# A two-layer mixer and attention tower on one core: the first step of the mixing phase written out, its loads regrouped

## What was changed

There is no longer one semaphore for 11 constant loads: the identity and the three layernorm rows (4 loads) have one, the score weights, `nreg` and the mask (7 loads) another. The three loads of the output weight go from ScalarE's queue to SyncE's, behind the constants and ahead of the later images of `x`, with a semaphore for each of the two tiles. VectorE, not GpSimd, subtracts the low part `LO`. Step 0 is written out on every engine: VectorE begins the first image's layernorm without waiting for the second group of constants, the second group's convolution (run 1, images 2 and 3) is finished between the row maxima of step 0, image 2's pointwise product and layernorms come after it, and run 2 is spread over steps 0, 1 and 2, run 3 over steps 3 to 5. GpSimd normalises image 0 before the powers of image 2, and the `wte` pieces start in step 1 with the two that don't accumulate, one step later than before.

```diff
@@ -130,7 +130,8 @@
         quad1_in = sem("quad1_in")
         rest_in = sem("rest_in")
         ff_in = sem("ff_in")
-        w_in = sem("w_in")
+        ln_in = sem("ln_in")
+        w_in = [sem(f"w_in{i}") for i in range(2)]
         wte_in = [sem(f"wte_in{a}") for a in range(NACC)]
         halo_set = sem("halo_set")
         s_cleared = sem("s_cleared")
@@ -185,12 +186,12 @@
         wte_v = io["wte"][0:WPIECE * L * WR, :].rearrange("(n p r) d -> n p (r d)", p=L, r=WR)
 
         WO_ROWS = ([(0, 128, 0)], [(128, 192, 0), (128, 192, 64)])
-        WO_LOADS = 3
+        WO_LOADS = (1, 2)
         raw = [g[0][:, :], g[1][:, :]]
         POOL_IMAGES = 16
         PIECES = 2
         HALF_HEADS = ((0, (0, 2 * HG)), (64, (HG, 2 * HG)))
-        FIRST_LOADS = 11
+        LN_LOADS, FIRST_LOADS = 4, 7
 
 
         def conv_done(k):
@@ -218,10 +219,10 @@
             sp.dma_start(taps[:], io["dw_w"].rearrange("(c p) k -> p c k", c=2)).then_inc(conv_in, 16)
             sp.dma_start(pw[0:DC], io["pw_w"].rearrange("(c p) e -> p c e", c=2)).then_inc(pw_in, 16)
             sp.dma_start(pw[DC:DC + 1, 0, :], io["pw_b"]).then_inc(pw_in, 16)
-            sp.dma_start(ident[:], io["ident"]).then_inc(first_in, 16)
-            sp.dma_start(ln_g[:], io["ln_g"].to_broadcast([L, D])).then_inc(first_in, 16)
-            sp.dma_start(ln_b[:], io["ln_b"].to_broadcast([L, D])).then_inc(first_in, 16)
-            sp.dma_start(ln_w[:], io["ln_w"].to_broadcast([L, D])).then_inc(first_in, 16)
+            sp.dma_start(ident[:], io["ident"]).then_inc(ln_in, 16)
+            sp.dma_start(ln_g[:], io["ln_g"].to_broadcast([L, D])).then_inc(ln_in, 16)
+            sp.dma_start(ln_b[:], io["ln_b"].to_broadcast([L, D])).then_inc(ln_in, 16)
+            sp.dma_start(ln_w[:], io["ln_w"].to_broadcast([L, D])).then_inc(ln_in, 16)
             sp.dma_start(wqk[:, 0, :], io["w_qk"][0:L]).then_inc(first_in, 16)
             for at, heads in HALF_HEADS:
                 for i, lo in enumerate(heads):
@@ -229,6 +230,9 @@
                                  io["w_qk"][L:D, lo:lo + HG]).then_inc(first_in, 16)
             sp.dma_start(nreg[:], io["nreg"]).then_inc(first_in, 16)
             sp.dma_start(mask[:], io["mask"]).then_inc(first_in, 16)
+            for i, parts in enumerate(WO_ROWS):
+                for lo, hi, at in parts:
+                    sp.dma_start(raw[i][at:at + hi - lo], wo_v[lo:hi]).then_inc(w_in[i], 16)
             for c in range(2):
                 sp.dma_start(x_pad[:, c, QUAD:2 * QUAD, HALO:HALO + L], x_v[:, c, QUAD:2 * QUAD]).then_inc(quad1_in, 16)
             for c in range(2):
@@ -242,8 +246,11 @@
         @block.gpsimd
         def _(pool):
             def wte_piece(n):
-                pool.wait_ge(wte_in[n % NACC], 16 * (n // NACC))
-                pool.dma_start(wte_acc[:, n % NACC], wte_v[n], accum_op=ALU.add).then_inc(wte_in[n % NACC], 16)
+                if n >= NACC:
+                    pool.wait_ge(wte_in[n % NACC], 16 * (n // NACC))
+                    pool.dma_start(wte_acc[:, n % NACC], wte_v[n], accum_op=ALU.add).then_inc(wte_in[n % NACC], 16)
+                else:
+                    pool.dma_start(wte_acc[:, n], wte_v[n]).then_inc(wte_in[n], 16)
 
             def rstd_1(k, q):
                 pool.wait_ge(ln1_stats, k + 1)
@@ -283,14 +290,13 @@
             pool.wait_ge(wqk_sq, 2)
             scale_1(0, 0)
             rstd_2(1, 1)
-            pool.wait_ge(w_hi, 1)
-            nc.gpsimd.tensor_tensor(w3[:, LO, :], raw[0], f32(w3[:, HI, :]), ALU.subtract).then_inc(w_lo, 1)
+            scale_1(1, 1)
+            normalise(0, 0)
+            rstd_1(2, 0)
+            rstd_2(2, 0)
             pool.wait_ge(rest_in, 32)
-            for n in range(NACC):
-                pool.dma_start(wte_acc[:, n], wte_v[n]).then_inc(wte_in[n], 16)
-            for k in range(B):
-                pieces = range(NACC + PIECES * (k - 1), min(NACC + PIECES * k, WPIECE)) if k > 0 else ()
-                step(k, k % 2, pieces, k + 2 < B, k + 1 < B)
+            for k in range(1, B):
+                step(k, k % 2, range(PIECES * (k - 1), min(PIECES * k, WPIECE)), k + 2 < B, k + 1 < B)
             pool.wait_ge(fix_ready, 1)
             pool.wait_ge(h_added, POOL_IMAGES)
             nc.gpsimd.tensor_tensor(h[:, 0:POOL_IMAGES, :], h[:, 0:POOL_IMAGES, :],
@@ -382,12 +388,15 @@
                     add_to_h(k - 2)
                 for j in range(3):
                     if k == 1:
-                        convolve(2, 6 + 2 * j, 8 + 2 * j)
-                    elif k > 1 and run <= NQUAD:
+                        convolve(2, 2 + 2 * j, 4 + 2 * j)
+                    elif k == 2 and j < 2:
+                        convolve(2, 8 + 2 * j, 10 + 2 * j)
+                    elif run == 3 and part > 0:
+                        at = 4 * (part - 1) + j
+                        convolve(3, at, at + (2 if j == 2 else 1))
+                    elif 3 < run <= NQUAD:
                         convolve(run, 3 * part + j, 3 * part + j + 1)
                     row_max(k, q, j)
-                    if k == 0:
-                        convolve(2, 2 * j, 2 * j + 2)
                 if ahead1:
                     low_part(k + 1, 1 - q)
                 if ahead2:
@@ -408,32 +417,48 @@
             nc.vector.memset(s_ps[:], 0.0).then_inc(s_cleared, 1)
             dve.wait_ge(conv_in, 16 * 3)
             convolve(0, 0, TAP_STEPS)
+            convolve(1, 0, 2)
+            ln1_a(0, 0)
+            convolve(1, 2, 3)
+            dve.wait_ge(ln_in, 16 * LN_LOADS)
+            ln1_b(0, 0)
+            ln1_a(1, 1)
+            ln2_a(0, 0)
+            convolve(1, 3, 4)
+            ln2_b(0, 0)
+            ln1_b(1, 1)
             dve.wait_ge(first_in, 16 * FIRST_LOADS)
             w_used = wqk[:].rearrange("p c h -> p (c h)")[:, 0:H + 2 * HG]
             nc.vector.tensor_tensor(w_used, w_used, w_used, ALU.mult).then_inc(wqk_sq, 1)
             dve.wait_ge(wqk_sq, 1)
             nc.vector.tensor_scalar(w_used, w_used, -float(D) ** -0.5, None, ALU.mult).then_inc(wqk_sq, 1)
             nc.vector.tensor_scalar(nneg[:], nreg[:, 0:1], -1.0, None, ALU.mult).then_inc(nneg_ready, 1)
-
-            ln1_a(0, 0)
-            convolve(1, 0, 2)
-            ln1_b(0, 0)
-            convolve(1, 2, 3)
-            ln2_a(0, 0)
-            ln1_a(1, 1)
-            ln2_b(0, 0)
-            ln1_b(1, 1)
-            convolve(1, 3, 4)
             ln2_a(1, 1)
             dve.wait_ge(wqk_sq, 2)
             scale_0(0, 0)
             low_part(0, 0)
             ln2_b(1, 1)
-            convolve(1, 4, TAP_STEPS)
+            dve.wait_ge(w_hi, 1)
+            nc.vector.tensor_tensor(w3[:, LO, :], raw[0], f32(w3[:, HI, :]), ALU.subtract).then_inc(w_lo, 1)
             dve.wait_ge(w_hi, 2)
             nc.vector.tensor_tensor(w3[64:128, ENDS, :], raw[1][64:128], f32(w3[64:128, ENDS, :]),
                                     ALU.subtract).then_inc(w_lo, 1)
-            for k in range(B - 2):
+
+            row_max(0, 0, 0)
+            convolve(1, 4, 6)
+            row_max(0, 0, 1)
+            convolve(1, 6, 8)
+            row_max(0, 0, 2)
+            low_part(1, 1)
+            scale_0(1, 1)
+            convolve(1, 8, TAP_STEPS)
+            inverse_sum(0, 0)
+            ln1_a(2, 0)
+            ln1_b(2, 0)
+            ln2_a(2, 0)
+            ln2_b(2, 0)
+            convolve(2, 0, 2)
+            for k in range(1, B - 2):
                 step(k, k % 2, True, True, k > 0, k > 1)
             def sum_heads(i):
                 src = f32(w3[:, i, :]).rearrange("p (h d) -> p d h", h=H)
@@ -543,22 +568,28 @@
             act.wait_ge(conv_in, 16 * 3)
             act.wait_ge(halo_set, 5)
             tap0(0)
-            for i, parts in enumerate(WO_ROWS):
-                for lo, hi, at in parts:
-                    act.dma_start(raw[i][at:at + hi - lo], wo_v[lo:hi]).then_inc(w_in, 16)
             tap0(1)
             relu(0)
             high_part(0, 0)
             take_xt(0, 0)
             relu(1)
-            act.wait_ge(w_in, 16 * WO_LOADS)
+            act.wait_ge(w_in[0], 16 * WO_LOADS[0])
             nc.scalar.activation(w3[:, HI, :], raw[0], ACT.Copy).then_inc(w_hi, 1)
+            high_part(1, 1)
+            act.wait_ge(w_in[1], 16 * WO_LOADS[1])
             nc.scalar.activation(w3[:, ENDS, :], raw[1], ACT.Copy).then_inc(w_hi, 1)
-            high_part(1, 1)
+            take_xt(1, 1)
+            act.wait_ge(w_lo, 2)
+            for j in range(3):
+                exps(0, 0, j)
+                take_g(0, 0, j)
+            take_g(0, 0, 3)
+            take_g(0, 0, 4)
             act.wait_ge(quad1_in, 32)
             tap0(2)
-            act.wait_ge(w_lo, 2)
-            for k in range(B):
+            relu(2)
+            high_part(2, 0)
+            for k in range(1, B):
                 step(k, k % 2, k + 2 < B, k + 1 < B, k > 0)
             take_probs_t(B - 1)
 
@@ -647,31 +678,31 @@
                 ins.then_inc(pv_ready, 1)
 
```

(30 more changed lines are left out.)

## The computation

```python
h = relu(layernorm(einsum('bdl,ed->ble', conv7_over_tokens(x), pw_w) + pw_b) * ln_g + ln_b)
h = h + attention(layernorm(h))      # 12 heads, e, p not used
h = h + ffn0(layernorm(h))
h = h + attn1(layernorm(h))
h = h + ffn1(layernorm(h))

# attention(x), per image:
xn = layernorm(x) * ln_w
Q = xn * W_qk[head]                              # queries and keys are the same
p = softmax(causal(Q @ Q.T / sqrt(192)))
out = (p @ (xn - mean(wte, axis=0))) / arange(1, 129)[:, None]
out = concat_heads(out) @ W_o.T                  # 12*192 -> 192
```

## Baseline

| what | value |
|---|---|
| time, median of 3 (lowest to highest) | 1041.69 us (1039.91 to 1041.78) |
| the profiled execution: its own time, and its span | 1041.88 us, 1040.1 us |
| TensorE matmuls busy, share of the span | 953.6 us, 92% |
| VectorE, ScalarE, GpSimd busy | 755.5 us (73%), 592.5 us (57%), 361.8 us (35%) |
| first transposition of an image (`o_ps`, image 0) starts | 29.38 us |
| first value product starts | 45.59 us |

### One profiled run, no edit

The page is one execution under the profiler, slowest core; times in us unless marked ns, Lnnn a source line. Parts: engine busy times, 40 slices in busy tenths (PEclk is TensorE's granted clock), DMA queues, the critical chain, the costliest instruction groups (busy, mean ns, idle before and its releaser), DMA issues. The chain is left out here.

```text
span 1040.1 us, 23965 instructions
## 1 busy us (share of the span) xinstructions
PE 953.6 (92%) x9250; PEld 844.4 (81%) x9250; DVE 755.5 (73%) x2213; ACT 592.5 (57%) x1823; POOL 361.8 (35%) x280
## 2 busy tenths in 40 slices
PE   0689999999999999999966899996999999789998
PEld 0468888888888888888755899995889889589997
DVE  4988877877787788655787865664777776468784
ACT  1457566756766675576525565452656666356563
POOL 0465565556556655544343212112101120011110
PEclk9889999999999999999997999996999999989999
DMA  8636545644654564000008200002000000001000
GB/s 186 171 62 122 101 92 115 121 91 94 123 110 92 105 123 92 1 2 2 1 1 195 68 1 2 1 5 56 3 3 2 3 3 3 2 9 32 24 31 31
DMA packets 24876, 59.18 MB, mean 57 GB/s; under 512 B 3399, under 2 KB 16316, under 8 KB 24509
## 3 DMA queue, kind: packets, MB, share of 16 engines
q0 software_dynamic: 7056, 38.54, 19.4%
q1 hardware_dynamic: 17404, 16.77, 6.9%
q10 hardware_dynamic: 304, 2.36, 0.8%
HBM read 54.21 MB, written 3.15 MB: 55 GB/s over the span
## 5 line engine op out<-in xcount | busy, mean ns | idle before, releaser
L504 ACT ACTIVATE probs<-s_ps,nmax 128x128 f32<-128x128 f32 x384 | 141.8, 439 | 6.0 <-DVE nmax L365 5.9
L498 ACT ACTIVATE probs_t<-ring 128x512 f32<-128x512 f32 x96 | 50.4, 598 | 138.1 <-PE ring L622 138.1
L250 POOL TENSOR_TENSOR rstd<-mv,nhalf 128x1 f32<-128x1 f32 x32 | 61.4, 1920 | 189.7 <-DVE mv L327 189.7
L1095 ACT ACTIVATE gf_f<-hid_ps_f,b 128x256 f32<-128x256 f32 x192 | 79.7, 466 | 80.2 <-PE hid_ps_f L1178 78.9
L311 DVE SCALAR_TENSOR_TENSOR conv<-x_pad,taps,conv 96x512 f32<-96x512 f32 (+1 forms) x108 | 113.7, 1071 | 2.0 <-ACT conv L519 2.0
L365 DVE CUSTOM_DVE_ANT_0 s_ps<-s_ps,mask 128x128 f32<-128x128 f32 x384 | 99.1, 321 | 14.5 <-PE s_ps L596 12.2
L881 POOL TENSOR_TENSOR rstd_f<-mv_f,nhalf 128x2 f32<-128x2 f32 x32 | 32.0, 1001 | 215.9 <-DVE mv_f L924 215.9
L504 ACT ACTIVATION_READ_ACCUMULATOR probs<-s_ps,nmax 128x1 f32 x384 | 107.0, 279 | 0.0
L264 POOL TENSOR_TENSOR probs<-probs,rinv 128x1536 f32<-128x1536 f32 x32 | 88.5, 2767 | 48.1 <-DVE rinv L373 48.1
L512 ACT ACTIVATE g<-ring 128x512 f32<-128x512 f32 (+1 forms) x160 | 93.4, 609 | 0.0
L1489 ACT ACTIVATE probs_t_a<-bank_a 128x384 f32<-128x384 f32 x128 | 55.6, 489 | 63.2 <-PE bank_a L1550 63.2
(11 more groups left out here) (195 smaller groups left out, 2656.5 us busy)
## 6 DMA issues: line engine op xcount, KB each, us to landing
wte_acc<-in_wte POOLq DMA_DIRECT2D x49, 768.0 KB, 6.9
cls_a<-in_a SPq DMA_DIRECT2D x10, 576.0 KB, 11.3
out<-h SPq DMA_DIRECT2D x16, 192.0 KB, 2.0
x_pad<-in_x SPq DMA_DIRECT2D x2, 1152.0 KB, 20.0
g<-in_w_o ACTq DMA_DIRECT2D x1, 1152.0 KB, 10.3
g<-in_w_o ACTq DMA_DIRECT2D x2, 576.0 KB, 14.1
raw<-in_ffn_w SPq DMA_DIRECT2D x2, 576.0 KB, 6.8
x_pad<-in_x SPq DMA_DIRECT2D x4, 192.0 KB, 7.1
```

What stands on the lines that cost most here:

```text
L504: ins = nc.scalar.activation(probs[:, q, i, :], s_ps[:, j, L * (i % HG):L * (i % HG) + L], ACT.Exp, bias=nmax[:, q, i:i + 1], scale=-1.0, ...
L1095: ins = nc.scalar.activation(gf[:, c, :], hid_ps[i][:, T2 * (c % 2):T2 * (c % 2) + T2], ACT.Gelu, bias=b1[:, c:c + 1])
```

## Forecast, written ahead of the run

After the start the mixing phase was taken as bound by TensorE, so early savings reach the end nearly whole: 1041.7 - 11 = 1030.7 us, with step 2's possible 1 us cost and the clock's return offsetting; range 1027 to 1035 us.

## On the chip

The kernel now needs 1.1% less time.

| | before | after |
|---|---|---|
| time, median of 4 runs (lowest to highest) | 1041.74 us (1039.91 to 1041.94) | 1029.54 us (1028.82 to 1030.91) |
| the profiled execution: its own time, and its span | 1041.88 us, 1040.1 us | 1030.91 us, 1029.1 us |

The ratio of the runs is 0.9888, with a 95% interval of 0.9871 to 0.9905: 10 to 13 us less.

A forecast was written before the change was run, and what follows sets the result against it.

The forecast's parts named there:

- The main cause: At the start: VectorE idles 12.5 us until the mask has landed, though the first layernorm needs only earlier loads.
- The remedy: At the start: with a semaphore per group the wait nearly goes; the chain starts at about 12.5 us instead of 22.77.
- First scores and value products: In step 0: first scores at about 24 us instead of 34.24, first value products near 31 instead of 45.6.
- What is given back: Steps 0 to 2: part of 14 us lost to VectorE's string of work, leaving 11 us; step 2 may cost 1.
- The term up to the first attending: Through step 1's last row maximum, at about 59.5 us: first attending at about 60.5 instead of 71.52, 11 us less.
- that of step 2: In step 2: its pointwise product waits for the last of run 2's convolution, which may cost 1 us.
- the 11 of the sum: Whole kernel: 11 us less, taken from 1041.7 us to give 1030.7.
- The clock: After the start: an earlier full clock may return as much as step 2 may cost, 1 us.
- The other side: Output weight at some 75 GB/s takes over 30 us, value products 2 us later, about 1044 us; slower chance 0.03.

## Afterwards

### Why the prediction was right, and where its parts were not

The forecast was 1030.7 us, and 1029.5 were measured. Its mechanism was that VectorE idles 12.5 us for the constants at the start, that all later steps are bound by TensorE at 15.06 us each, and that a lead won before them reaches the end. The main cause of the measured gain is this wait: it is gone, and 10.8 us of lead were left when both kernels had come to 15.06 us a step.

- **The main cause held, and is shown.** With the three loads of the output weight put behind the constants in the kernel before, and nothing else changed, it took 1030.42 us, 0.9894 of before (0.9877 to 0.9910), against 0.9888 for the whole change. The mask landed 2.1 us after its issue instead of 13.3, VectorE's wait for it fell from 12.5 to 0.5 us, and the second attending started 11.9 us earlier. Conversely, the changed kernel with the weight back in ScalarE's queue and one semaphore for all constants took 1038.91 us, and its first layernorm's second half began 8.0 us later, its second attending 8.1.
- **The remedy: there are two, and each is nearly enough.** The forecast said that the wait goes by a semaphore per group, and named the competition of the weight's transfer beside it. With all constants on one semaphore again and the weight behind them, the kernel took 1030.38 us, and no engine waited for any of the 11 loads. With the semaphores split and the weight in ScalarE's queue it took 1031.70 us, with 2.3 us of the wait left. So the two don't add up, and the order of the queue is enough without the split and without the new step 0. The split alone, in the kernel before, was not run.
- **First scores and value products: right.** About 24 and 31 us were forecast, 24.88 and 31.02 measured, and VectorE's full-height subtraction took 2.55 us, as its half-height one.
- **What is given back: right in sum by luck, wrong in place.** The forecast had 3 of 14 us given back before the first attending, which was to start at 60.5 us, and 1 us in step 2. Measured, the last row maximum of step 1 was done at 54.9 us, not 59.5, and the first attending started at 55.57, 16 us earlier than before, with nothing given back; step 2 then took 19.8 us instead of 15.1. The term up to the first attending was mis-sized by 5 us to one side and that of step 2 (1 us forecast, 4.8 measured) by 4 to the other. The lead that was left, 10.8 us, was the 11 of the sum because the two errors cancel. It fell because VectorE has the convolution of images 4 to 7 to finish in steps 1 and 2: with ten of its twelve instructions cut to one column, step 2 took 15.06 us and the second attending started 6.4 us earlier.
- **The clock: the wrong sign in step 2.** An earlier full clock was to return about 1 us. It did come earlier: step 1's scores took 3.56 us (40.70 to 44.26) instead of 6.34 (57.67 to 64.01). But the value products of steps 1 and 2, before which TensorE had stood still for 1.7 and 3.0 us, took 7.03 and 6.91 us where each took 5.35 before; the first eight of step 2's took some 0.6 us each and those from 72.6 us on 0.40, and the granted clock was 0.88 from 70 to 80 us, where the kernel before had 1.00. In the kernel with one semaphore for all constants the first scores came at the same time, the clock from 40 to 45 us was 0.50 instead of 1.00, and the second attending was 0.4 us later: as far as these two executions show, little of the early clock reached the steady steps.
- **The other side didn't come.** The feared case was the output weight trickling in at some 75 GB/s, over more than 30 us. No run shows that rate: its three loads landed 9.1, 10.0 and 13.7 us after their issue, that is from 9.04 to about 24 us (some 157 GB/s for 2.36 MB, an estimate from these times), and ScalarE, which copied the second tile at 26.27 us, waited for no transfer.
- **The rewritten step 0 is worth little at the end.** Against the old step with the same queue it brings the first value product 3.5 us forward (31.02 and 34.54) and step 1's scores 5.9, but by the second attending it is 1.1 us behind. In time the two don't differ: 1029.54 and 1030.42 us, with overlapping runs. While the constants are late it does gain: with the old queue and one semaphore it took 1038.91 us against 1040.63, 2.7 us less at the second attending.

Open is the small rest: the medians differ by 12.2 us and the lead in the traces is 10.8. From the second attending to the end of the span the profiled executions of the eight kernels took 951.2 to 954.9 us, and those of the six whose later code is the same 951.2 to 953.9, so that up to some 3 us between single executions is not to be read as an effect of an edit.

### What to carry to other kernels

When an engine waits at the start for a small constant, look at what else is in flight: order a large load behind the small ones in one queue before splitting semaphores or rewriting the step, and try each remedy alone, since two of them can take away the same wait. Read a lead at the point from which both kernels run with the same step; here 17 us at step 1 were 10.8 at step 3, and only those counted. Work that is deferred to win the first step has to be paid while the engine that holds it is still the slowest.

### What was not expected of the hardware

Two VectorE operations were stretched while GpSimd worked. In the kernel before, the product of 128x192 elements that fills `hc` took 5.21 us beside GpSimd's subtraction of 5.05 us, where its median is 0.42; the subtraction moved to VectorE took 2.55 in the changed kernel, so that VectorE spent less by doing it itself (2.55 + 0.42 against 5.21).

```profile
34.52 5.05 POOL L287 TENSOR_TENSOR w<-g,w 128x2304 fp32r<-128x2304 f32 x1
34.58 5.21 DVE L347 SCALAR_TENSOR_TENSOR hc<-h,mv,ln_w 128x192 f32<-128x192 f32 x1
```

In step 2 of the changed kernel two convolution instructions took 3.85 us (from 61.77 us on) beside GpSimd's normalisation of 2.75 us (from 61.66 on), and the next two, at 66.50 us, 1.40 without it. The Trainium skill, "SBUF — State Buffer", section "Who interferes with whom", says that a VectorE instruction with two inputs in SBUF contends with a GpSimd instruction that reads SBUF, and calls the ports that they share an exclusive lock. The traces agree: 3.85 is 1.40 and most of 2.75, and the 5.21 us cover the 5.05 of the subtraction.
